# Top-1 routed adaLN block on one core: last steps of three engines in another order, a fifth product bank, one blank tail for each row load

## Chip, cores and metric

The kernel runs on one core of one Trainium2 chip. The metric is the device time of one execution in microseconds; the median of several runs is what two kernels are compared by. A profiled execution of the kernel before gives the trace that is read here.

## Reference

Eight batch elements of 512 tokens with 128 features go through one block with adaptive layer norm: single-head causal attention with rotary embedding, and a feed-forward part that adds a shared SwiGLU to a routed one, in which each token goes to the one of 32 experts that its router logits choose. Cut to what matters:

```python
h = layernorm(x) * (1 + ca) + sa
x = x + ga * attention(h)
h = layernorm(x) * (1 + cb) + sb
shared = swiglu(h, sg, su, sd)
logits = h @ gate_w
e = argmax(logits); score = sigmoid(max(logits))
routed = swiglu(h * score, rg[e], ru[e], rd[e])   # tokens sorted by expert
return x + gb * (shared + routed)
```

## The kernel before

**First part: the batch elements.** `batches` runs steps in which each engine works on several of the eight elements at once (attention of one, layer norm of the next, routing and shared feed-forward of the two before). What the steps leave over for the last elements stands in a function `drain` of each engine, in an order that is written out by hand. The change is there. `last` is element 7, `last + -1` element 6. For one element the steps that matter are:

- `second_t` (TensorE, line 771) transposes the normalised rows that VectorE's `normalise` made; `second_out` (ScalarE, 1111) brings them out as `ht2` with the modulation; `route` (TensorE, 778) makes the router's logits from `ht2`.
- `choose` (VectorE, 1411) finds the expert and the one-hot rows; `sigmoid_exp` (ScalarE, 1130) and `score_of` (VectorE, 1428) make the score; `rank` (TensorE, 796) and `ranks_out` (VectorE, 1434) make each token's place among the rows of its expert.
- `rows_again` (TensorE, 789) turns `ht2` back to rows, and `scaled_out` (ScalarE, 1134) writes them, times the score, beside the token.
- `shared_up` n = 0 to 3 (TensorE, 806), `shared_tanh` (ScalarE, 1142) and `shared_act` (VectorE, 1455) are the shared SwiGLU in quarters; `half_down` (TensorE, 837) makes its output for half of an element, and `gated_out` (VectorE, 1473) adds that to the tokens. For element 7 `shared_tanh` applies Silu itself, which needs another function table.
- `scatter` (GpSimd, 600) sends a quarter of an element's tokens (128 rows of 385 numbers) to their places in `sorted_rows` in DRAM. Quarters 0 and 2 of elements 6 and 7 wait for the `gated_out` of their half; quarter 0 also for `scaled_out` and `ranks_out`.

All products of the drain that are read by other engines use four PSUM banks in rotation (`DRAIN_USES`, `DRAIN_BANKS`, lines 120 to 123): a bank is written again when the semaphore `q_out` says that its last product has been read. `BY` is the bank of the attention values, free in the drain after `attention_out` of element 7.

**Second part: the experts.** After the last scatter has landed, SyncE (lines 504 to 540) loads the sorted rows, expert by expert: 32 blocks of 128 rows, then 8 overflow blocks of two 64-row pieces. The overflow pieces have ends ("tails") without tokens, which are blanked in DRAM by a copy of 64 blank rows to an address that was computed on the chip and is read from `tail_row` into registers of SyncE's sequencer (`TENSOR_LOAD`, then a copy whose address is such a register). Block e's load is followed, for e = 7 to 14, by the blanking of two tails:

```python
for e in range(E):
    load_first(e)
    if e == TAILS_FROM - 1:
        sp.wait_ge(expert_done, EXPERT_STEPS)
    if TAILS_FROM - 1 <= e < TAILS_FROM - 1 + PARTS[1] - E:
        k = E + e - (TAILS_FROM - 1)
        blank_tails(pieces_in(k), pieces_in(k + 1))
load_overflow(E, PARTS[1])
```

For each block TensorE transposes the rows (`rows_turned`, 962), multiplies with the expert's up weights (`expert_up`, 989), and two blocks later with its down weights (`expert_down`, 1021); ScalarE and VectorE do the activation and the gate, GpSimd scatters 128 output rows for each block. At the change between the parts VectorE sorts (`sort`, 1540) and TensorE multiplies without use (`stay_awake`, 845) while it waits.

Of the kernel before, what the change touches and what calls it, by code (L numbers as in the profile page):

```python
# [27 lines left out]
NB = 8  # L28
T = 512
TILES = T // P  # L30
HEADS = 16
HEAD_D = D // HEADS
E = 32
F = 256
FC = F // P
# [69 lines left out]
def in_order(step, drain=()):  # L105
# [13 lines left out]

DRAIN_USES = [  # L120
    ("down", LAST - 2), ("s0", LAST - 1), ("s1", LAST - 1), ("s2", LAST - 1), ("s3", LAST - 1), ("down0", LAST - 1),
    ("s0", LAST), ("down1", LAST - 1), ("s1", LAST), ("s2", LAST), ("s3", LAST), ("down0", LAST), ("down1", LAST)]
DRAIN_BANKS = [0, 1, 2, 3]

LAYER_NORMS = in_order(lambda b: [(1, b - 1), (0, b + 2)], [(1, LAST)])

# [30 lines left out]
def block_program(nc, x, w_q, w_k, w_v, gate_w, sg_w, su_w, sd_w, rg_w, ru_w, rd_w, c, wmod, table, sel, out):  # L157
    with ExitStack() as ctx:
# [3 lines left out]
        def sem(name):  # L162
            return ctx.enter_context(nc.semaphore(name))
# [174 lines left out]
        norm2_done = sem("norm2_done")  # L338
        t_full = [sem("t_full0"), sem("t_full1")]
        t_out = [sem("t_out0"), sem("t_out1")]  # L340
        q_full = [sem(f"q_full{n}") for n in range(4)]
        q_out = [sem(f"q_out{n}") for n in range(4)]
        rot_done = sem("rot_done")
        s_full = sem("s_full")
        max_done = sem("max_done")
# [34 lines left out]
        c_dout = sem("c_dout")  # L380
        unsorted = [sem(f"unsorted{n}") for n in range(4)]
        BT = bank[0:2]
        BQ = bank[2:6]
        BS = bank[4:6]
        BY = bank[6]
        BR = bank[7]
# [42 lines left out]
        def pieces_in(end):  # L429

            return PIECES * (end - E)
# [25 lines left out]
        def _(sp):  # L457
# [61 lines left out]
            def blank_tails(first, end):  # L519

                for row in row_starts(mybir.EngineType.SP, tail_row, first, end - first):
                    sp.dma_start(sorted_rows[bass.ds(row, PIECE)], sorted_rows[0:PIECE]).then_inc(tails_kept, 16)  # L522
# [10 lines left out]
            for e in range(E):  # L533
                load_first(e)
                if e == TAILS_FROM - 1:
                    sp.wait_ge(expert_done, EXPERT_STEPS)
                if TAILS_FROM - 1 <= e < TAILS_FROM - 1 + PARTS[1] - E:
                    k = E + e - (TAILS_FROM - 1)
                    blank_tails(pieces_in(k), pieces_in(k + 1))
            load_overflow(E, PARTS[1])  # L540

            def landed(end):
# [125 lines left out]
        def _(pe):  # L668
# [29 lines left out]
            def product_bank(kind, b):  # L698

                bk, before = product_of(kind, b)  # L700
                if before:
                    pe.wait_ge(q_out[bk], before)
                elif bk >= 2:
                    pe.wait_ge(exp_done, NB * TILES)
                return BQ[bk], q_full[bk]

# [208 lines left out]
            def drain():  # L915

                last = At(LAST)
                values(last, 1)
                probs_turned(last, 2)
                route(last + -1)  # L920
                probs_turned(last, 3)
                values(last, 2)
                values(last, 3)
                rank(last + -1)
                shared_down(last + -2)
                shared_up(last + -1, 0)
                rows_again(last + -1)
                shared_up(last + -1, 1)
                shared_up(last + -1, 2)
                second_t(last)  # L930
                shared_up(last + -1, 3)
                route(last)
                half_down(last + -1, 0)
                rows_again(last)
                shared_up(last, 0)
                rank(last)
                half_down(last + -1, 1)
                shared_up(last, 1)
                shared_up(last, 2)
                shared_up(last, 3)  # L940
                half_down(last, 0)
                half_down(last, 1)
# [10 lines left out]
            table_rows()  # L953
            stay_awake(AWAKE_AFTER_TABLE)

            for n in range(4):
                pe.wait_ge(q_out[n], products_in(n))
            for n in range(2):
                pe.wait_ge(t_out[n], uses_of_bank(T_USES, n))
# [98 lines left out]
        def _(act):  # L1058
# [133 lines left out]
            def drain():  # L1192

                last = At(LAST)
                scaled_out(last + -2)
                exponentials(last, 2)
                probs_out(last, 1)
                shared_tanh(last + -2, 2)
                second_out(last + -1)
                exponentials(last, 3)  # L1200
                shared_tanh(last + -2, 3)
                probs_out(last, 2)
                probs_out(last, 3)
                shared_tanh(last + -1, 0)
                sigmoid_exp(last + -1)
                shared_tanh(last + -1, 1)
                scaled_out(last + -1)
                shared_tanh(last + -1, 2)
                second_out(last)
                shared_tanh(last + -1, 3)  # L1210
                sigmoid_exp(last)
                scaled_out(last)

                for n in range(2 * FC):
                    shared_tanh(last, n)

            gates_out(0)

# [77 lines left out]
        def _(dve):  # L1296
# [298 lines left out]
            def drain():  # L1595
# [11 lines left out]
                attention_out(last)  # L1607
                statistics(last, 1)
                gated_out(last + -2, "down", 0, TILES)
                shared_act(last + -1, 0)  # L1610
                normalise(last, 1)
                ranks_out(last + -1)
                score_of(last + -1)
                shared_act(last + -1, 1)
                shared_act(last + -1, 2)
                choose(last)
                gated_out(last + -1, "down0", 0, TILES // 2)
                score_of(last)
                shared_act(last + -1, 3)
                ranks_out(last)  # L1620
                gated_out(last + -1, "down1", TILES // 2, TILES)
                shared_act(last, 0)
# [87 lines left out]
```

## Time and profile before

| | |
|---|---|
| median of 3 runs | 264.53 us (263.94 to 265.03) |
| profiled execution: time | 263.04 us |
| profiled execution: span, first to last instruction | 261.2 us |
| mean granted TensorE clock | 0.975 |
| busy in the span: TensorE, its weight loads, VectorE | 89%, 70%, 70% |
| ScalarE, GpSimd | 42%, 46% |
| share of the chain that ended last: TensorE, SyncE's queue, VectorE, issue | 68%, 8%, 8%, 5% |

The chain that ended last is followed back from the last instruction, at each step to what released it. In the first 171 us and from 207 us on it lies nearly all on TensorE. Between them it leaves TensorE, for VectorE, GpSimd and then SyncE's queue. The drain runs from about 151 to 180 us, the blocks of the experts from 183 to 234 us, the overflow blocks from there to the end.

### The profile page before, as it was taken

How to read it: one execution, taken by the hardware profiler on the slowest of the kernel's cores; microseconds unless marked ns; L12 is line 12 of the kernel's file. 1: busy time of each engine (PE TensorE's matmuls, PEld its weight loads, DVE VectorE, ACT ScalarE, POOL GpSimd, SP SyncE). 2: the span in 40 equal slices, each digit the busy share in tenths (PEclk: the TensorE clock that was granted, in tenths of full speed). 3: DMA queues.
4: the chain of work that ended last, by engine and by line, in shares of the span. 5: the costliest groups of instructions: out<-in, count | busy, mean ns of one | idle time of the engine just before them, and what ended most of it. 6: DMA issues, size and time to landing. Idle time of an engine off the chain costs nothing.

```text
span 261.2 us, 5156 instructions
## 1 busy us (share of the span) xinstructions
PE 231.6 (89%) x1538; PEld 183.7 (70%) x1538; DVE 182.9 (70%) x648; ACT 109.5 (42%) x307; POOL 119.0 (46%) x142
## 2 busy tenths in 40 slices
PE   1689999999999999999999995888997799999940
PEld 1434775868968878779688794863897699986620
DVE  2632479899999999999888997756365366664530
ACT  2025344447245443472472724510444365534710
POOL 1322353432340572582544867362076355775550
PEclk9997799999999999999999999999999999999995
DMA  6999999999200011010113942134766796531000
GB/s 156 314 338 358 341 296 348 348 307 324 84 0 3 13 64 49 30 64 30 62 63 92 307 167 91 63 131 161 239 176 194 212 358 213 151 105 37 15 18 9
DMA packets 31259, 41.32 MB, mean 158 GB/s; under 512 B 3884, under 2 KB 26424, under 8 KB 31224
## 3 DMA queue, kind: packets, MB, share of 16 engines
q1 hardware_dynamic: 27896, 32.49, 41.4%
q0 software_dynamic: 3328, 8.41, 9.1%
q8 instruction: 16, 0.26, 0.5%
q14 instruction: 19, 0.16, 0.2%
HBM read 25.98 MB, written 17.01 MB: 165 GB/s over the span
## 4 chain that ended last, share of the span: by engine, by line
PE 68%; SPq 8%; DVE 8%; issue 5%; DMA 3%; ACT 3%; POOL 2%; POOLq 0%; ACTq 0%; DVEq 0%
PE bank L724 11%; PE bank L813 8%; PE bank L767 7%; PE bank L998 6%; PE bank L745 6%; PE bank L833 5%; SPq L522 4%; PE bank L1030 4%; PE bank L1006 3%; PE bank L754 3%; SPq L516 3%; PE bank L731 3%; PE bank L785 2%; PE bank L687 2%; SPq L440 2%
## 5 line engine op out<-in xcount | busy, mean ns | idle before, releaser
L660 POOL DMA_INDIRECT out<-tok x40 | 39.3, 983 | 37.3 <-DVE tok L1658 30.2
L597 POOL TENSOR_TENSOR arena<-arena 128x512 f32<-128x512 f32 x16 | 20.3, 1267 | 46.6 <-issue 36.9
L611 POOL DMA_INDIRECT sorted_rows<-tok,pos_all x32 | 32.0, 1001 | 13.3 <-issue 7.2
L724 PE MATMUL bank<-arena,w_qk 128*128 128x512 f32 x64 | 35.4, 661 | 1.2 <-ACT arena L1079 0.9
L1647 DVE TENSOR_TENSOR tok<-tok,bank 128x256 f32<-128x256 f32 x40 | 16.8, 420 | 27.7 <-PE bank L1030 14.2
L998 PE MATMUL bank<-tok,w_gu 128*128 128x128 f32 x256 | 33.9, 276 | 0.6 <-ACT tok L1280 0.6
L813 PE MATMUL bank<-ht,w_sgu 128*128 128x256 f32 x128 | 32.4, 380 | 0.0
L998 PEld LDWEIGHTS bank<-tok,w_gu 128*128 128x128 f32 x256 | 31.1, 192 | 1.0 <-issue 0.5
L1389 DVE TENSOR_TENSOR arena<-bank,tab 128x512 f32<-128x512 f32 x32 | 21.7, 678 | 7.2 <-PE bank L724 7.1
L767 PEld LDWEIGHTS bank<-arena 128*128 128x128 f32 x160 | 21.3, 191 | 7.2 <-issue 6.5
L1285 ACT ACTIVATE tok<-bank 128x256 f32<-128x256 f32 x40 | 15.3, 384 | 23.1 <-PE bank L998 18.3
L745 PE MATMUL bank<-arena 128*128 128x128 f32 (+3 forms) x64 | 23.5, 454 | 0.3 <-ACT arena L1090 0.3
L813 PEld LDWEIGHTS bank<-ht,w_sgu 128*128 128x128 f32 x128 | 22.0, 191 | 1.9
L767 PE MATMUL bank<-arena 128*128 128x128 f32 x160 | 21.9, 275 | 0.0
L1108 ACT COPY arena<-bank 128x128 f32<-128x128 f32 (+3 forms) x32 | 13.8, 431 | 15.4 <-PE bank L754 15.4
L1090 ACT ACTIVATE arena<-bank,neg_max 128x128 f32<-128x128 f32 (+3 forms) x32 | 16.9, 529 | 7.7 <-DVE neg_max L1397 7.6
L1030 PE MATMUL bank<-arena,tok 128*128 128x128 f32 x128 | 19.7, 277 | 0.0
L1280 ACT COPY tok<-bank 128x128 f32<-128x128 f32 x40 | 10.6, 267 | 19.8 <-PE bank L966 18.1
L1397 DVE TENSOR_REDUCE neg_max<-bank 128x1 f32<-128x128 f32 (+3 forms) x32 | 15.4, 483 | 3.9 <-PE bank L747 3.8
L724 PEld LDWEIGHTS bank<-arena,w_qk 128*128 128x128 f32 x64 | 11.3, 206 | 9.1 <-issue 3.7
L1030 PEld LDWEIGHTS bank<-arena,tok 128*128 128x128 f32 x128 | 16.9, 192 | 0.8 <-issue 0.8
L575 POOL TENSOR_TENSOR rstd<-var_eps,minus_half 128x4 f32<-128x4 f32 x16 | 16.6, 1040 | 1.3
(154 smaller groups left out, 447.6 us busy)
## 6 DMA issues: line engine op xcount, KB each, us to landing
sorted_rows<-w_gu SPq DMA_DIRECT2D x1, 6352.5 KB, 23.9
tok<-sorted_rows SPq DMA_DIRECT2D x32, 192.5 KB, 4.4
w_gu<-in_L_ffn_routed_gate_w SPq DMA_DIRECT2D x4, 1024.0 KB, 13.5
w_gu<-in_L_ffn_routed_up_w SPq DMA_DIRECT2D x4, 1024.0 KB, 12.1
tok<-in_L_attn_x SPq DMA_DIRECT2D x8, 256.0 KB, 5.2
sorted_rows<-sorted_rows SPq DMA_DIRECT2D x16, 96.2 KB
tok<-sorted_rows SPq DMA_DIRECT2D x16, 96.2 KB
out<-tok POOLq DMA_INDIRECT x40
```

Source lines behind the costliest of these rows:

```text
L597: nc.gpsimd.tensor_tensor(qkt[:, b.k % 2, m], rope_parts[:, 2 * m], rope_parts[:, 2 * m + 1], ALU.add).then_inc(rot_done, 1)
L611: nc.gpsimd.indirect_dma_start(out=sorted_rows, out_offset=bass.IndirectOffsetOnAxis(ap=pos_all[:, b.k, j:j + 1], axis=0), in_=tok[:, b.k, ...
L660: nc.gpsimd.indirect_dma_start(out=out_rows, out_offset=bass.IndirectOffsetOnAxis(ap=rows_in[:, o.k % RING, C_NUM:C_NUM + 1].bitcast(I32), ...
L724: nc.tensor.matmul(to[:, :], w_qk[:, n], ht[:, b.k % 2], start=True, stop=True).then_inc(full, 1)
L745: nc.tensor.matmul(BS[j % 2][:, 0:(j + 1) * P], qkt[:, b.k % 2, 0, j * P:(j + 1) * P], qkt[:, b.k % 2, 1, 0:(j + 1) * P], start=True, stop ...
L767: last = nc.tensor.matmul(BY[:, j * D:(j + 1) * D], probs_t[:, j % 2, k], values_of[:, b.k % 2, k], start=(k == 0), stop=(k == j))
L813: last = nc.tensor.matmul(to[:, gu * T // 2:(gu + 1) * T // 2], w_sgu[:, gu, ch * P:(ch + 1) * P], ht2[:, b.k % 2, half * T // 2:(half + 1 ...
L998: last = nc.tensor.matmul(to[:, n * P:(n + 1) * P], w_gu[:, b.k, n * P:(n + 1) * P], rows_t[:, b.k % 2], start=True, stop=True)
L1030: last = nc.tensor.matmul(RD[b.k % 2][:, 0:D], r_act_t[:, b.k % 3, ch], w_down[:, b.k, ch], start=(ch == 0), stop=(ch == FC - 1))
L1090: nc.scalar.activation(probs[:, j % 2, 0:(j + 1) * P], BS[j % 2][:, 0:(j + 1) * P], ACT.Exp, bias=neg_max[:, j:j + 1], scale=1.0, accum_ou ...
L1389: V.tensor_tensor(rope_parts[:, n], BQ[bk][:, :], sines if n % 2 else cosines, ALU.mult).then_inc(q_out[bk], 1)
L1647: V.tensor_tensor(dest, r_silu[:, b.k % 2], RU[b.k % 3][:, F:2 * F], ALU.mult).then_inc(c_act, 1)
```

## The change

Three things are changed, and none of them changes what is computed.

- **Banks**: the bank of the values becomes the fifth bank in the rotation of the drain, and the order of the uses changes in one place (`s1` of element 7 ahead of `down1` of element 6). The first use of the new bank waits for `attention_out` of element 7.
- **Order**: the drains of TensorE, ScalarE and VectorE are written in another order. GpSimd's is left as it is.
- **Tails**: one blank tail follows each of 16 row loads (e = 7 to 22), with one register load each, in place of two tails after each of 8.

```diff
 DRAIN_USES = [
     ("down", LAST - 2), ("s0", LAST - 1), ("s1", LAST - 1), ("s2", LAST - 1), ("s3", LAST - 1), ("down0", LAST - 1),
-    ("s0", LAST), ("down1", LAST - 1), ("s1", LAST), ("s2", LAST), ("s3", LAST), ("down0", LAST), ("down1", LAST)]
-DRAIN_BANKS = [0, 1, 2, 3]
+    ("s0", LAST), ("s1", LAST), ("down1", LAST - 1), ("s2", LAST), ("s3", LAST), ("down0", LAST), ("down1", LAST)]
+DRAIN_BANKS = [0, 1, 2, 3, 4]
...
-        BQ = bank[2:6]
+        BQ = bank[2:7]
...
-                if TAILS_FROM - 1 <= e < TAILS_FROM - 1 + PARTS[1] - E:
-                    k = E + e - (TAILS_FROM - 1)
-                    blank_tails(pieces_in(k), pieces_in(k + 1))
+                n = e - (TAILS_FROM - 1)
+                if 0 <= n < pieces_in(PARTS[1]):
+                    blank_tails(n, n + 1)
...
                 if before:
                     pe.wait_ge(q_out[bk], before)
+                elif bk == 4:
+                    pe.wait_ge(x2_done, NB)
...
                 shared_up(last + -1, 3)
+                half_down(last + -1, 0)
                 route(last)
-                half_down(last + -1, 0)
+                shared_up(last, 0)
                 rows_again(last)
-                shared_up(last, 0)
+                shared_up(last, 1)
                 rank(last)
                 half_down(last + -1, 1)
-                shared_up(last, 1)
                 shared_up(last, 2)
...
                 shared_tanh(last + -1, 1)
-                scaled_out(last + -1)
                 shared_tanh(last + -1, 2)
                 second_out(last)
+                scaled_out(last + -1)
                 shared_tanh(last + -1, 3)
                 sigmoid_exp(last)
-                scaled_out(last)
 
-                for n in range(2 * FC):
-                    shared_tanh(last, n)
+                shared_tanh(last, 0)
+                shared_tanh(last, 1)
+                scaled_out(last)
+                shared_tanh(last, 2)
+                shared_tanh(last, 3)
...
                 gated_out(last + -2, "down", 0, TILES)
+                score_of(last + -1)
                 shared_act(last + -1, 0)
                 normalise(last, 1)
+                shared_act(last + -1, 1)
                 ranks_out(last + -1)
-                score_of(last + -1)
-                shared_act(last + -1, 1)
+                gated_out(last + -1, "down0", 0, TILES // 2)
+                choose(last)
                 shared_act(last + -1, 2)
-                choose(last)
-                gated_out(last + -1, "down0", 0, TILES // 2)
+                shared_act(last + -1, 3)
                 score_of(last)
-                shared_act(last + -1, 3)
                 ranks_out(last)
                 gated_out(last + -1, "down1", TILES // 2, TILES)
```

The lists of `q_full` and `q_out` and the final wait of TensorE on them grow from four to five. Two lines are added ahead of TensorE's functions, so the line numbers behind line 703 differ by 2 to 4.

What the order of the instructions becomes is shown at three places. **VectorE in the drain**, from the `gated_out` of element 5 on (line 1479 before, 1483 now; bank3 and bank4 are `s0` and `s1` of element 6). Before:

```order
L1479 TENSOR_TENSOR tok<-tok,bank2 128x4x128
L1463 SCALAR_TENSOR_TENSOR sh_silu<-sh_tanh,bank3 128x256
L1470 SCALAR_TENSOR_TENSOR sh_act_t<-sh_silu,bank3 128x256
L1377 TENSOR_SCALAR normed2<-tok,mean_var,rstd 128x128 x4
L1437 TENSOR_TENSOR ranks<-bank7,ranks 128x160
L1441 TENSOR_TENSOR own_rank<-ranks,onehot 128x128
L1444 TENSOR_REDUCE rank_own<-own_rank 128x4
L1447 TENSOR_SCALAR past_first<-rank_own 128x4
L1450 SCALAR_TENSOR_TENSOR past_first<-past_first,first 128x4
L1453 TENSOR_TENSOR pos_all<-past_first,rank_own 128x4
L1430 TENSOR_SCALAR top_den<-top_exp 128x4
L1432 RECIPROCAL score<-top_den 128x4
```

Now:

```order
L1483 TENSOR_TENSOR tok<-tok,bank2 128x4x128
L1434 TENSOR_SCALAR top_den<-top_exp 128x4
L1436 RECIPROCAL score<-top_den 128x4
L1467 SCALAR_TENSOR_TENSOR sh_silu<-sh_tanh,bank3 128x256
L1474 SCALAR_TENSOR_TENSOR sh_act_t<-sh_silu,bank3 128x256
L1381 TENSOR_SCALAR normed2<-tok,mean_var,rstd 128x128 x4
L1467 SCALAR_TENSOR_TENSOR sh_silu<-sh_tanh,bank4 128x256
L1474 SCALAR_TENSOR_TENSOR sh_act_t<-sh_silu,bank4 128x256
L1441 TENSOR_TENSOR ranks<-bank7,ranks 128x160
```

The two instructions of the score stand ahead of the activation and of the normalising, and the second quarter's activation ahead of the ranks.

**TensorE in the drain**, from `second_t` of element 7 to the first product of `rank` (lines 775 and 799 before, 777 and 801 now). Before:

```order
L775 MATMUL bank0<-tab,normed2 128x128 x4
L813 MATMUL bank2<-ht2,w_sgu 128x256 x2
L785 MATMUL bank7<-w_router,ht2 128x32 x4
L833 MATMUL bank3<-arena,sh_act_t 128x128 x4
L793 MATMUL bank1<-tab,ht2 128x128 x4
L813 MATMUL bank4<-ht2,w_sgu 128x256 x2
L799 MATMUL bank7<-onehot,upper_b 128x160
```

Now:

```order
L777 MATMUL bank0<-tab,normed2 128x128 x4
L815 MATMUL bank6<-ht2,w_sgu 128x256 x2
L835 MATMUL bank2<-arena,sh_act_t 128x128 x4
L787 MATMUL bank7<-w_router,ht2 128x32 x4
L815 MATMUL bank3<-ht2,w_sgu 128x256 x2
L795 MATMUL bank1<-tab,ht2 128x128 x4
L815 MATMUL bank4<-ht2,w_sgu 128x256 x2
L801 MATMUL bank7<-onehot,upper_b 128x160
```

The first half of element 6's shared output (line 835) stands ahead of the logits (787), two quarters of element 7 stand ahead of the ranks, and bank6 is the bank of the values.

**SyncE's queue**, from the first eight row loads on (516 the row load, 440 the register load, 522 the tail). Before:

```order
L516 DMA tok<-sorted_rows 128x385 x8
L440 TENSOR_LOAD tail_row
L522 ISA
L522 DMA sorted_rows<-sorted_rows 16x1540
L522 ISA
L522 DMA sorted_rows<-sorted_rows 16x1540
L516 DMA tok<-sorted_rows 128x385
```

Now:

```order
L516 DMA tok<-sorted_rows 128x385 x8
L440 TENSOR_LOAD tail_row
L522 ISA
L522 DMA sorted_rows<-sorted_rows 16x1540
L516 DMA tok<-sorted_rows 128x385
```

The round of five instructions between two row loads becomes one of three, and there are 16 such rounds in place of 8.

## Rows read from the trace of the kernel before

**Rows 1.** Chain that ended last, around the last scatter: start us, us, what.

```profile
172.21 0.43 DVE tok L1479
177.23 2.76 DMA sorted_rows<-tok,pos_all
```

**Rows 2.** The same chain, SyncE's queue, from the ninth load to the sixteenth.

```profile
186.11 0.58 SPq L516
...
202.33 0.57 SPq L516
202.94 0.47 SPq L440
203.58 0.54 SPq L522
204.30 0.52 SPq L522
204.87 2.59 DMA tok<-sorted_rows
```

**Rows 3.** Timeline of TensorE, blocks: start, us, instruction [idle before <- releaser].

```profile
193.11 0.27 PE L966 MATMUL bank<-tab,tok 128*128 128x128 f32 x1
...
197.97 1.16 PE L998 MATMUL bank<-tok,w_gu 128*128 128x128 f32 x8 [0.24 <-ACT tok L1280]
...
207.51 0.33 PE L966 MATMUL bank<-tab,tok 128*128 128x128 f32 x1 [0.86 <-DMA tok<-sorted_rows]
...
219.17 0.27 PE L966 MATMUL bank<-tab,tok 128*128 128x128 f32 x1
```

**Rows 4.** Timeline of VectorE in the drain.

```profile
158.19 1.11 DVE L1377 TENSOR_SCALAR normed<-tok,mean_var,rstd 128x128 f32<-128x128 f32 x4
...
164.48 0.29 DVE L1414 TENSOR_REDUCE top_logit<-bank 128x4 f32<-128x128 f32 x1 [0.93 <-PE bank L785]
...
165.99 0.42 DVE L1479 TENSOR_TENSOR tok<-tok,bank 128x256 f32<-128x256 f32 x1
166.32 0.16 DVE L1430 TENSOR_SCALAR top_den<-top_exp 128x4 f32<-128x4 f32 x1
...
166.61 0.39 DVE L1463 SCALAR_TENSOR_TENSOR sh_silu<-sh_tanh,bank 128x256 f32<-128x256 f32 x1
...
167.38 0.32 DVE L1437 TENSOR_TENSOR ranks<-bank,ranks 128x160 f32<-128x160 f32 x1
...
168.85 0.41 DVE L1479 TENSOR_TENSOR tok<-tok,bank 128x256 f32<-128x256 f32 x1
```

**Rows 5.** Timeline of ScalarE in the drain.

```profile
157.26 0.20 ACT L1132 ACTIVATE top_exp<-top_logit 128x4 f32<-128x4 f32 x1
...
162.51 0.81 ACT L1079 ACTIVATE ht<-bank,mod_cols 128x512 f32<-128x512 f32 x1
...
167.95 1.28 ACT L1151 ACT_TABLE_LOAD   x1
```

**Rows 6.** Timeline of TensorE in the drain.

```profile
159.35 0.66 PE L775 MATMUL bank<-tab,normed 128*128 128x128 f32 x4 [0.25 <-DVE normed L1377]
159.85 1.03 PE L813 MATMUL bank<-ht,w_sgu 128*128 128x256 f32 x4
163.37 1.08 PE L785 MATMUL bank<-w_router,ht 128*128 128x32 f32 x8 [2.49 <-ACT ht L1079]
164.28 1.14 PE L833 MATMUL bank<-arena,sh_act_t 128*128 128x128 f32 x8
```

**Rows 7.** Timeline of GpSimd: quarter 0 of element 7.

```profile
173.44 0.96 POOL L611 DMA_INDIRECT sorted_rows<-tok,pos_all  x1 [1.48 <-DVE tok L1479]
```

**Rows 8.** Register loads of SyncE by line: ns min/median/max, first and last start.

```profile
L440 SPq TENSOR_LOAD <-tail_row x8: 471/479/684, 183.7 to 202.9; - x8
L440 SPq TENSOR_LOAD <-first_row x8: 468/478/681, 214.6 to 228.3; - x8
L547 SPq TENSOR_LOAD <-used_pieces x1: 275/275/275, 230.1 to 230.1; - x1
```

More of the change, by code:

```diff
@@ L340, in block_program @@
         t_out = [sem("t_out0"), sem("t_out1")]
-        q_full = [sem(f"q_full{n}") for n in range(4)]
-        q_out = [sem(f"q_out{n}") for n in range(4)]
+        q_full = [sem(f"q_full{n}") for n in range(5)]
+        q_out = [sem(f"q_out{n}") for n in range(5)]
         rot_done = sem("rot_done")
@@ L954, in _ @@
             stay_awake(AWAKE_AFTER_TABLE)
-            for n in range(4):
+            for n in range(5):
                 pe.wait_ge(q_out[n], products_in(n))
```

## Prediction, made before the changed kernel was run

> **What bounds the kernel now.** I read the chain of waits that ended last first, then the timelines of the engines that it passes through. On the chain, around 172 to 180 us, see that TensorE has left it: VectorE's last but one `gated_out` ends at 172.64, and the last scatter is issued at 177.23 and lands 2.76 later, at 179.99 [rows 1]. GpSimd began element 7 at 173.44, 0.80 after that `gated_out` [rows 7], so its scatters go out every (177.23 - 173.44) / 3 = 1.26. SyncE may load rows only after that landing. Then see in the chain on SyncE that the row loads e = 8 to 15 are issued at 186.11 to 204.87, seven rounds of 2.68 on average; an undisturbed one (202.33 to 204.87) takes 2.54, and its load lands after 2.59 [rows 2]. Last see in TensorE's timeline that the blocks need less than that: from e = 15 to 23 it turns the rows every (219.17 - 207.51) / 8 = 1.457, but block 15 waited 0.86 for its rows [rows 3]. So two things stand in the way between the parts: the last scatter, and the rate at which SyncE issues. The change touches both. The profiled execution took 263.04 with a span of 261.2; the median of the runs is 264.53. I make the sum on the trace and take it off the median. A difference under 0.5% (1.3 us) counts as no change.
>
> **Drain: scores, layer norm, logits.** `score_of` of element 6 now waits ahead of the first quarter's activation. ScalarE's exponential ends at 157.46 [rows 5]; the score takes 0.29 (166.32 to 166.61) and an activation 0.77 (166.61 to 167.38) [rows 4], so `normalise` starts at 158.6 and not at 158.19, and what is behind it is 0.4 late. `second_t` then runs 159.75 to 160.4 (159.35 and 0.66 [rows 6]). What is gained comes next: `scaled_out` of element 6 no longer stands ahead of `second_out`, which took 0.81 from 162.51 on [rows 5] and now runs 160.45 to 161.25. TensorE by then does quarter 3 (160.25, 1.03) and `half_down` (1.14), both now ahead of `route` [rows 6]; the second quarter's activation, which `half_down` needs, is done at 158.6 + 1.11 + 0.77 = 160.5, in time. With the overlap of neighbours, `route` starts at about 162.2, ends 1.08 later at 163.3, and not at 164.45.
>
> **Drain: ranks, tokens, scatter.** VectorE then does `choose` (164.48 to 165.99: 1.51), two activations (0.77 each), the score (0.29), `ranks_out` (167.38 to 168.85: 1.47) and `gated_out` (0.41) [rows 4]: 163.3 + 1.51 + 1.54 + 0.29 + 1.47 + 0.41 = 168.5, against 169.26. Quarter 2 of element 6 may go out 0.80 later, at 169.3. After it six scatters stand back to back: the last at 169.3 + 5 x 1.26 = 175.6, against 177.23, a gain of **1.6**. GpSimd is what is late next: element 7 would be ready for quarter 0 at about 171.7 (estimate, from the same durations), just when GpSimd gets there (171.8). If either is later, this gain shrinks one for one. The bounds: nothing (the 0.4 grows and `route` does not move), and 1.9 (VectorE's own gain, if GpSimd kept up).
>
> **Costed at nothing.** The fifth bank: its first use waits for `attention_out` of element 7, which stands ahead of all that rows 4 show, so it is done; what it gives is that quarter 3 needs no bank of element 5. The table load for Silu (1.28 [rows 5]) moves ahead of `scaled_out` of element 7: it starts when the third quarter's activation is read, about 165.6, and VectorE is not ready for element 7 before 168.5, so 2.9 us cover it; without that cover it would cost up to 1.28. The sort starts earlier by about what the scatters gain, and SyncE needs its table only after eight loads.
>
> **Tails.** A round loses one tail, 203.58 to 204.30, 0.72 [rows 2], and comes to 1.82. It also loads one register instead of two. On SyncE a load of two values took 0.479 and one of one value 0.275 [rows 8]; I take 0.275, since it is the same instruction on the same engine, and get 1.62. As bound stands the price of two values, 1.82. The rounds before had 0.14 above the undisturbed one; with that it is 1.76. There are now 16 rounds. Load 8 goes out at 186.11 - 1.6 - 0.72 - 0.20 = 183.6, load 23 at 183.6 + 15 x 1.76 = 210.0, and lands 2.59 later, at **212.6**. TensorE unhindered would turn block 8 at 193.11, and block 23 at 193.11 + 15 x 1.457 = 214.97; about 0.4 is lost at block 10, where it waits for ScalarE (0.24 of it shows as idle [rows 3]), a wait that stays. Less 1.6 that is **213.8**. So rows are there 1.2 ahead of TensorE, and TensorE is the bound. Block 23 was at 219.17: the gain at this place is **5.4**, of which 1.6 come from the drain and 3.8 from waits for rows that go.
>
> **What follows block 23.** Seven more blocks at the same pace, then the overflow blocks. Load 23 was issued at about 204.87 + 8 x 0.57 = 209.4 and is now at 210.0, so the overflow loads, which began with the register load at 214.6 [rows 8], start 0.6 later, while block 32 is wanted 5.4 earlier than 219.17 + 9 x 1.457 = 232.3. That leaves over 10 us for a round and a landing [rows 2]. They wait for all tails, whose last is issued before load 23. Nothing is given back.
>
> **Sum.** 264.53 - 5.4 = **259.1** (span 255.8).
>
> **Rivals.**
> - *A register load has a fixed price, and SyncE stays the bound.* For it: none of the 16 loads of two values took less than 0.468, and only one row has one value [rows 8]. Against it: that row is on the same queue. Rounds of 1.82 + 0.14: load 8 at 183.8, load 23 at 213.2, landed at 215.8; the gain is 3.4 and the time 261.1. The Trainium skill ("DMA: Bandwidth & Descriptors", Latency and other measured facts) speaks for this rival and further: it puts a floor of about 600 ns under a `tensor_load` and has loads unrolled to amortize it, which is the reverse of one load for each tail. The row of 0.275 here contradicts that floor; by it, as an estimate, a round would be 2.1 and the time 263.
> - *The drain gains nothing.* VectorE gets to the ranks no sooner, because the score's wait holds the layer norm or the logits come late. Then only the waits for rows go: 3.8, and 260.7. For it: 0.4 is lost for certain at the start; against it: `second_out` stood behind a wait for the score that is gone.
> - *Slower: SyncE stalls in each round.* The sequencer's rounds are now twice as many, and each register load is a trip that can be slow (up to 0.684 [rows 8]). Block 23 comes later than before when load 8 + 15 rounds + 2.59 pass 219.17, that is from rounds of 2.2 on. Were one round as far above its 1.62 as the mean round with two tails is (2.68 - 1.82 = 0.86), it would be 2.48: load 23 at 220.8, landed at 223.4, 4.2 late: 268.7. For it: the loads of two values have such outliers in both groups of eight; against it: the seven rounds together were only 0.98 above seven undisturbed ones.
> - *Faster blocks are given back* by another limit, such as output rows that land late or overflow rows: no change, 264.5. For it: nothing has yet been tried at this pace through blocks 12 to 15; against it: blocks 15 to 23 ran at 1.457 with the same work on all engines [rows 3].
>
> **How the numbers follow.** My forecast has 0.60, with 258.0 to 260.4 as its own range (drain gain from 0.6 to 1.9, and half a per cent between measurements). SyncE stays the bound: 0.17. The drain gains nothing: 0.13. Slower: 0.04. Given back: 0.06. The first three hold 0.90 and lie between 258.0 and 261.9 with their bounds; that is the range, since some of each falls outside. Faster by over 0.5% (below 263.2) are the first three but for a few hundredths: 0.88; same 0.07; slower 0.05.
>
> **What the profile of after would show.** Right: TensorE has no wait for rows at blocks 12 to 23; rounds on SyncE of 1.6 to 1.8, with register loads near 0.28; `route` of element 7 ends about 1.2 earlier; the last scatter is issued at 175.6 and follows five others without a gap. Wrong would be: register loads of 0.48 and waits for rows at blocks 16 to 23 (the first rival); a last scatter at 177 (the second); a wait of VectorE for the score's exponential that holds `normalise` by more than 0.4; or blocks that turn slower than every 1.457 with rows long there.

## The result: 257.54 us, and the profile after

The changed kernel took **257.54 us** (median of 6 runs, 256.5 to 258.0) against 264.04 for the kernel before, run beside it (6 runs, 263.62 to 265.03): a ratio of 0.9748, 95% interval 0.9718 to 0.9777. The prediction was 259.1, with a range from 258.0 to 261.9: the direction and the two mechanisms held, and the gain, 6.5 us, lies above the forecast 5.4 and the time 0.46 below the range. The profiled execution after took 256.51, with a span of 254.6. Medians are over all runs, while ratios leave out the five runs that fell in a slower state of the chip (three of `e4_before_again`, one of `e8_awake0`, one of the kernel before beside e5 to e8).

What the sum spoke of can be read off the same views; this execution reached the drain 0.59 earlier, and of each difference between clock times that much is not counted as the change's. On TensorE's timeline, blocks of the experts (answers to [rows 3]):

```profile
180.61 0.38 PE L968 MATMUL bank<-tab,tok 128*128 128x128 f32 x2
...
190.54 0.27 PE L968 MATMUL bank<-tab,tok 128*128 128x128 f32 x1
...
195.46 1.16 PE L1000 MATMUL bank<-tok,w_gu 128*128 128x128 f32 x8 [0.30 <-ACT tok L1284]
...
212.84 0.27 PE L968 MATMUL bank<-tab,tok 128*128 128x128 f32 x1
...
227.94 0.43 PE L1008 MATMUL bank<-w_gu,tok 128*64 x1 [0.34 <-DVE tok L1651]
```

No wait for rows is left; the wait for ScalarE at block 10, which the prediction kept, is there with 0.30. Block 8, which was at 193.11, is at 190.54, and block 23 at 212.84 and not at 219.17. SyncE's queue (answers to [rows 2] and [rows 8]: loads 8 to 11 of its timeline, a slow round between loads 12 and 13, load 23; then its register loads by line, with minimum, median and maximum in ns):

```profile
182.43 0.57 SPq L516 DMA_DIRECT2D tok<-sorted_rows  x1
183.48 0.57 SPq L522 DMA_DIRECT2D sorted_rows<-sorted_rows  x1
184.10 0.58 SPq L516 DMA_DIRECT2D tok<-sorted_rows  x1
185.16 0.53 SPq L522 DMA_DIRECT2D sorted_rows<-sorted_rows  x1
185.74 0.57 SPq L516 DMA_DIRECT2D tok<-sorted_rows  x1
186.79 0.53 SPq L522 DMA_DIRECT2D sorted_rows<-sorted_rows  x1
187.36 0.57 SPq L516 DMA_DIRECT2D tok<-sorted_rows  x1
...
189.04 0.58 SPq L516 DMA_DIRECT2D tok<-sorted_rows  x1
...
191.35 0.57 SPq L516 DMA_DIRECT2D tok<-sorted_rows  x1
...
208.72 4.43 SPq L516 DMA_DIRECT2D tok<-sorted_rows  x9
```

```profile
L440 SPq TENSOR_LOAD <-tail_row x16: 264/276/514, 181.0 to 207.5; - x16
L440 SPq TENSOR_LOAD <-first_row x8: 466/477/624, 213.3 to 226.6; - x8
```

A load of one value takes 276 ns at the median, one of two values still 477. An undisturbed round takes 1.64 (forecast 1.62); load 8 at 182.43 and load 23 at 208.72 stand 15 rounds of 1.753 on average apart (forecast 1.76). The drain on GpSimd (answers to [rows 1] and [rows 7]), and the two additions on VectorE that its scatters wait for:

```profile
168.00 0.96 POOL L611 DMA_INDIRECT sorted_rows<-tok,pos_all  x1 [2.88 <-DVE tok L1483]
169.27 0.96 POOL L611 DMA_INDIRECT sorted_rows<-tok,pos_all  x1 [0.30 <-issue]
170.88 0.96 POOL L611 DMA_INDIRECT sorted_rows<-tok,pos_all  x1 [0.66 <-issue]
...
174.67 0.97 POOL L611 DMA_INDIRECT sorted_rows<-tok,pos_all  x1 [0.30 <-issue]
```

```profile
167.31 0.41 DVE L1483 TENSOR_TENSOR tok<-tok,bank 128x256 f32<-128x256 f32 x1
...
169.66 0.42 DVE L1483 TENSOR_TENSOR tok<-tok,bank 128x256 f32<-128x256 f32 x1 [0.67 <-PE bank L835]
```

The last scatter is at 174.67 and not at 177.23. Quarter 2 of element 6 (168.00) follows the end of its addition (167.72) by 0.28, and quarter 0 of element 7 (170.88) follows its own (170.08) by 0.80. The chain that ended last now passes from VectorE's sort to TensorE without a step on GpSimd or SyncE:

```profile
177.83 0.17 DVE tail_col L1588
178.04 0.38 PE bank L856 x2
178.42 0.22 PE bank L857 x2
178.64 0.22 PE bank L858 x2
178.86 1.91 PE bank L851 x4
180.92 0.27 ACT tok L1284
```

SyncE's queue, 8% of the chain before, has 0% of it now. L851 is `stay_awake`, matmuls whose results nobody reads ("filling matmuls" below).

**How the traces are laid side by side.** Executions differ by up to 2.8 us in when they reach the reciprocal `row_inv`, early in the drain, and no experiment touches the part ahead of it. So times are taken from its start (153.75 in the trace of before, 153.16 in that of after):

| from `row_inv` to | before | after | gain |
|---|---|---|---|
| the last scatter | 23.48 | 21.51 | 1.97 |
| the first rows turned on TensorE | 29.42 | 27.45 | 1.97 |
| the overflow blocks | 80.58 | 74.78 | 5.80 |

The drain gave 1.97, and the stage from the first rows to the overflow blocks, 51.16 before and 47.33 after, gave 3.83.

### The profile page after: what moved, and what is told of

Its sections match the earlier page's. It is cut to its first block, busy times and chain, and to the rows that moved or that the text cites. A ratio compares the mean times of both kernels' runs of the same rounds, so it can differ in the third digit from the quotient of the medians.

```text
span 254.6 us, 5164 instructions
## 1 busy us (share of the span) xinstructions
PE 229.9 (90%) x1538; PEld 182.7 (72%) x1538; DVE 182.6 (72%) x648; ACT 109.1 (43%) x307; POOL 119.0 (47%) x142
## 4 chain that ended last, share of the span: by engine, by line
PE 76%; DVE 11%; issue 4%; ACT 2%; DMA 1%; POOL 1%; ACTq 1%; POOLq 0%; SPq 0%; DVEq 0%
PE bank L726 12%; PE bank L1000 11%; PE bank L815 8%; PE bank L769 7%; PE bank L747 6%; PE bank L1032 5%; PE bank L835 5%; PE bank L1008 3%; PE bank L756 3%; PE bank L787 2%; PE bank L733 2%; PE bank L687 2%; PE bank L968 2%; DMA w_gu<-in_L_wmod 1%; PE bank L777 1%
## 5 line engine op out<-in xcount | busy, mean ns | idle before, releaser
L1155 ACT ACTIVATE sh_tanh<-bank 128x256 f32<-128x256 f32 x28 | 10.7, 384 | 15.5 <-PE bank L815 15.4
```

## The experiments

Each ratio is to the kernel before, run in the same series on the same chip. "Drain" is from `row_inv` to the last scatter, "stage" from the first rows turned to the overflow blocks.

**Each part alone.** `e1_tails_only` is the kernel before with this edit; `e2_drain_only` is the change without it.

```
-                if TAILS_FROM - 1 <= e < TAILS_FROM - 1 + PARTS[1] - E:
-                    k = E + e - (TAILS_FROM - 1)
-                    blank_tails(pieces_in(k), pieces_in(k + 1))
+                n = e - (TAILS_FROM - 1)
+                if 0 <= n < pieces_in(PARTS[1]):
+                    blank_tails(n, n + 1)
```

> The kernel before with only the tails changed (one after each of 16 loads). Terms as read from the two traces: block 0 starts where it did, the waits for rows at blocks 12 to 15 go, 3.8 us: 1.4% under the kernel before, ratio 0.9856, block 23 turned 3.8 earlier counted from the last scatter's landing. Rival, that the tails bring more than the waits they remove (overflow rows, output rows): 4.5 to 6.5 us, ratio under 0.983. Rival, that without the drain's change the rows are later than TensorE and waits remain: under 3 us.

> The changed kernel with the tails as before (two after each of eight loads). Terms as read: the last scatter lands 2.0 to 2.1 earlier counted from the start of the drain, SyncE's rounds of 2.54 and more bound the blocks again, so the whole gains what the landing gains: 2.0 us, ratio 0.992. Rival, that the blocks' start is set by the sort and not by the landing, makes no difference here, as block 15 waits for rows in either case. Rival, that the drain's order brings more than its scatters show: over 2.8 us, ratio under 0.989.

Tails alone: 259.8, ratio 0.9862 (0.9833 to 0.989), drain 23.48 as before, stage 47.38 with no wait for rows. Drain alone: 261.86, ratio 0.9921 (0.99 to 0.9942), drain 21.52, stage 51.93, with five waits for rows, the first and the last of them:

```profile
195.77 0.33 PE L968 MATMUL bank<-tab,tok 128*128 128x128 f32 x1 [0.46 <-DMA tok<-sorted_rows]
...
205.50 0.33 PE L968 MATMUL bank<-tab,tok 128*128 128x128 f32 x1 [0.91 <-DMA tok<-sorted_rows]
```

So the two places are separate: each part moves its own and leaves the other's. In this execution the drain alone kept 1.18 of its 1.96 at the overflow blocks (79.40 from `row_inv`); the rest went into longer waits for rows.

**Both again, and before again**, no edit:

> The changed kernel unchanged, for the spread and for the sum of the parts on one chip. If the two parts add, 3.8 + 2.0 = 5.8 us, ratio 0.978; if something comes only from both together, 6.5 us and more, ratio 0.975 or less.

> The kernel before against itself, for the spread: ratio 1.000 with an interval of some 0.3%. If the start of the program differs between executions by itself (as the granted clock in the first 33 us of the two traces suggests), this trace reaches the drain's first instruction at another time than the first trace of the same kernel, by up to 0.6 us.

The change repeated at 257.27, ratio 0.9748 (0.9728 to 0.9769); before at 264.08, 0.9989 (0.9959 to 1.0019). Each trace had a surprise. The change's stage took 48.17, with a wait for rows that the first trace lacks:

```profile
211.69 0.33 PE L968 MATMUL bank<-tab,tok 128*128 128x128 f32 x1 [0.17 <-DMA tok<-sorted_rows]
```

And the drain of before took 24.36 and not 23.48: in the windows of its TensorE (the third value from the end of a row is the granted clock) the clock falls behind the wait of 2.48 for `ht`, a wait that the change shortens:

```profile
162.82 1.08 PE L785 MATMUL bank<-w_router,ht 128*128 128x32 f32 x8 [2.48 <-ACT ht L1079]
163.73 1.70 PE L833 MATMUL bank<-arena,sh_act_t 128*128 128x128 f32 x8
```

```profile
160.00:164.00 4.00, 1.52 (x12) 1.18 (x11) 2.16 (x9) 2.36 (x7) 1.92 (x2) 1.00 0.41 150
164.00:168.00 4.00, 4.00 (x22) 3.58 (x22) 2.75 (x10) 1.86 (x6) 0.99 (x2) 0.57 0.01 2
```

`half_down` on L833 takes 1.70, against 1.14 in [rows 6] for the same eight matmuls: a granted clock of 0.57 is a stretch spent mostly at 1.2 GHz, the lower level.

**The gap filled.** `e5_filled_gap` is before with two groups of filling matmuls in that wait:

```
                 shared_up(last + -1, 3)
+                stay_awake(2)
                 route(last)
```

> The kernel before with two matmuls without use (as in the stay_awake it already has) put ahead of the logits of element 7, where TensorE waits 2.5 us. Theory of the clock: the granted clock falls after that wait in part of the executions (0.53 in 164 to 166 us of the second trace of the kernel before, with the products there nearly twice as long and the last scatter 0.9 later), and the change gains by closing the wait. Then this is faster by 0.4 to 0.9 us, ratio 0.9966 to 0.9985, its trace has a clock of 1.00 from 160 to 170 us, and it has fewer late runs. Rival, that the surplus over the terms is chance between runs: ratio 1.000, and late runs as before.

The wait fell from 2.49 to 0.78, the drain stayed at 23.48 and the clock at 1.00; the time was 263.93, ratio 0.9995 (0.9969 to 1.0021). The gain that the theory of the clock forecast isn't seen, though the interval reaches the upper part of it.

**The fifth bank taken back.**

```
-DRAIN_BANKS = [0, 1, 2, 3, 4]
+DRAIN_BANKS = [0, 1, 2, 3]
```

> The changed kernel with four banks in the drain's rotation. The prediction costs the fifth bank at nothing: then same as the changed kernel, ratio 0.975 to the kernel before. Theory from its trace: the second quarter of element 7 would need the bank of the third quarter of element 6, which is read at 164.8, while TensorE gets there at 163.7; the ranks stand behind it, so ranks and the last scatter come 0.3 to 0.6 later: ratio 0.977.

258.5, ratio 0.9797 (0.9763 to 0.9831); the drain took 22.51, the first rows came 28.44 after `row_inv`. Without the bank VectorE waits for the ranks' matmul, and the addition for the first half of element 7 comes late too:

```profile
166.73 0.33 DVE L1441 TENSOR_TENSOR ranks<-bank,ranks 128x160 f32<-128x160 f32 x1 [0.35 <-PE bank L803]
...
171.08 0.42 DVE L1483 TENSOR_TENSOR tok<-tok,bank 128x256 f32<-128x256 f32 x1 [1.18 <-PE bank L835]
```

So in the change's order taking the bank back costs 1.0 of the drain's 1.97, about twice what was expected.

**The score behind the layer norm again** (`score_of` of element 6 moved two lines down), and **no filling matmuls between the sort and the first block**:

```
-AWAKE_BEFORE_TABLE, AWAKE_AFTER_TABLE = 6, 2
+AWAKE_BEFORE_TABLE, AWAKE_AFTER_TABLE = 6, 0
```

> The changed kernel with the score of element 6 behind the layer norm of element 7 on VectorE. In its trace VectorE waits 0.50 for the exponential of the score ahead of the activation and the layer norm. Without that the layer norm, the logits and the scatters come 0.36 earlier: 0.3 us under the changed kernel, ratio 0.9735, and the last scatter is issued 21.2 after the start of the attention's output where it was 21.5. Rival, that the score is then late for the scaled rows of element 6: no gain.

> The changed kernel without the two matmuls without use behind the table. Theory: since the loads go out earlier, the start of the blocks hangs on the sort, the table and these matmuls (1.75 us up to 180.61) and not on the landing of the rows (first load issued at 177.29); without them block 0 starts when its rows land, 0.1 to 0.9 earlier, and the whole gains as much where TensorE is the bound afterwards: ratio 0.972 to 0.9745. Rival, that the rows land at just that time, or SyncE's loads bound blocks 20 to 23: no gain, 0.975.

The score later: drain 21.08, 0.43 shorter, first rows 27.01; but 257.77, ratio 0.9766 (0.9738 to 0.9795), no better than the change. In this trace the gain was lost in the stage, 48.11, with a wait for rows of 0.32 at 212.01, as in that of e3. Without the filling matmuls: 258.37, ratio 0.9772 (0.9733 to 0.981). TensorE came to the first rows 0.68 earlier (26.77) and had to wait for them, and then its first blocks ran in part at the lower clock; the windows are those of 178 to 186:

```profile
180.19 0.73 PE L968 MATMUL bank<-tab,tok 128*128 128x128 f32 x2 [1.07 <-DMA tok<-sorted_rows]
180.94 1.60 PE L1000 MATMUL bank<-tok,w_gu 128*128 128x128 f32 x8
```

```profile
178.00:182.00 4.00, 2.50 (x15) 1.79 (x16) 0.89 (x5) 0.53 (x2) 0.00 (x0) 0.93 0.75 209
182.00:186.00 4.00, 4.00 (x25) 3.82 (x25) 0.84 (x2) 1.35 (x5) 0.00 (x0) 0.64 0.88 285
```

The stage took 49.10, so the overflow blocks came 75.87 after `row_inv`, against 74.78 and 75.63 in the two traces of the change. What the chain shows as 1.91 us of idle work pays for itself in these traces; the intervals of the times overlap.

**Why 0.28 and 0.80.** Quarter 2 of element 6 has one wait; quarter 0 has three: for the scaled rows, the ranks and the addition. `e9_wait_order` lists the addition's wait first, by which, on the expectation below, it becomes the one that the scatter itself carries; `e12_two_waits` leaves the order and drops the wait for the ranks for elements 6 and 7.

```
 def scatter(b, j):
+    if j == 0 or (j == 2 and b.k >= HALVED):
+        bk, before = product_of(down_uses(b, j), b)
+        pool.wait_ge(q_out[bk], before + 1)
     if j == 0:
         bk, before = use_of("h2", b)
         pool.wait_ge(t_out[bk], before + 1)
         pool.wait_ge(pos_done, b.k + 1)
-    if j == 0 or (j == 2 and b.k >= HALVED):
-        bk, before = product_of(down_uses(b, j), b)
-        pool.wait_ge(q_out[bk], before + 1)
```

> The change, with the waits of GpSimd's scatter of quarter 0 listed in the reverse order: the wait for the value's addition (gated_out) becomes the one that the scatter itself carries, and the two for the ranks and for the scaled rows come ahead of it as waits of their own. In every trace with the change's drain or the old one, quarter 0 of element 7 goes out 0.80 to 0.81 after the end of gated_out, and quarter 2 of element 6, which carries one wait alone, 0.28 after. Theory: the difference of 0.52 is spent on the waits behind the one that ends last. Then quarter 0 of element 7 follows the scatter before it with a gap of about 0.30, at 170.5 instead of 170.88 on the clock of the after trace, and the last scatter stands 21.15 behind the start of row_inv instead of 21.51 or 21.52; the time falls by at most 0.35 us, and by nothing where the row loads bind instead. Rival: the 0.80 belongs to quarter 0 in another way (the descriptors of the element's rows): still 0.80, last scatter 21.51, no change.

> The change, with one of the three waits of quarter 0's scatter left out for elements 6 and 7 (the one for the ranks, which the value's addition follows on the same engine, so that the other wait covers it). Theory of e9: each wait behind the one that ends last costs half of the 0.52, so quarter 0 of element 7 goes out about 0.54 after gated_out, not 0.80; last scatter 21.25 behind row_inv. Rival: 0.80 as before, or 0.28 at once.

With the order changed, quarter 0 of element 7 goes out 0.46 behind its addition (171.02 to 171.48), with the gap of a scatter that waits for nothing, and the drain takes 21.17; quarter 2's scatter is on record as waiting for ScalarE's scaled rows, long done, so the name is not to be trusted there:

```profile
168.95 0.96 POOL L611 DMA_INDIRECT sorted_rows<-tok,pos_all  x1 [3.10 <-ACT tok L1140]
170.22 0.96 POOL L611 DMA_INDIRECT sorted_rows<-tok,pos_all  x1 [0.30 <-issue]
171.48 0.96 POOL L611 DMA_INDIRECT sorted_rows<-tok,pos_all  x1 [0.30 <-issue]
```

With two waits it still goes out 0.79 behind (170.13 to 170.92), drain 21.51. So it is not a price for each wait (three and two give the same), but goes by which one is listed last. What fits is that a late wait that stands ahead of the scatter by itself costs about half a microsecond, and one that the scatter carries doesn't; no view shows which wait it carries. The Trainium skill ("Perfetto Trace Analysis", Identifying Dependency Chains) says that an instruction that waits on several engines may get semaphore instructions of their own ahead of it; the two runs agree with that, and put 0.34 at least (0.80 less 0.46) on where the late wait stands. In time, e9 made 257.32, ratio 0.9753 (0.9708 to 0.9798): the same as the change, and its first rows came 27.57 after `row_inv`, no sooner than the change's 27.45. The chain of the change's trace says why: the sort and the matmuls behind it start the blocks, not the last scatter.

**The tails spread.** `e10_spread` puts a tail behind two of three row loads; `e11_all_three` adds e9's order and e7's place of the score.

```
                 n = e - (TAILS_FROM - 1)
-                if 0 <= n < pieces_in(PARTS[1]):
-                    blank_tails(n, n + 1)
+                if n >= 0 and n % 3 < 2:
+                    n = 2 * (n // 3) + n % 3
+                    if n < pieces_in(PARTS[1]):
+                        blank_tails(n, n + 1)
```

> The change, with the 16 single tails put behind two of three row loads (loads 7, 8, 10, 11, 13, 14 and so on, the last behind load 29 or 30) instead of behind each of loads 7 to 22. In the after trace SyncE's round is 1.64 and TensorE's block 1.45, so that the lead of the rows shrinks by 0.19 in each block up to load 23, and two of three other traces of that tail scheme show a wait for rows of 0.17 and 0.32 at the block turned at about 212. Theory: the lead is then used up in some executions, and this costs up to 0.8 us (blocks to overflow 47.33 us without the wait, 48.17 and 48.11 with it). With the mean round at (2 x 1.64 + 0.57) / 3 = 1.28, the lead grows instead: no wait for rows in the trace, 47.33 to 47.4 from the first rows turned to the overflow blocks, and a median 0.2 to 0.6 us below the change's. Rival: the later tails delay the overflow rows or the loads of blocks 24 to 31, and a wait appears there: same or slower.

> The change with the score of element 6 behind the layer norm again, the order of quarter 0's waits of e9 and the tails of e10. Theory: the earlier drain (0.44 by the score, whose gain was seen in the drain of its own run, 21.08 against 21.51, and was gone at the overflow blocks, where the rows came late) now reaches the end, since the rows keep their lead: last scatter about 20.7 to 20.8 behind row_inv (0.3 and 0.44 of it may overlap, so 20.7 to 21.1), overflow blocks 47.4 behind the first rows, and 0.6 to 1.2 us less than the change: 256.3 to 256.9. Rival: the block start is bound by the sort and TensorE's filling matmuls, or the rows land no earlier: nothing gained beyond e10.

The lead of the rows shrinks faster than the expectation of e10 has it, by about 0.27 in each block (rounds of 1.753 and blocks of 1.487 on average from 8 to 23). Spread: 256.92, ratio 0.9724 (0.9688 to 0.9761), stage 47.45, no wait for rows. All three: 257.03, ratio 0.9735 (0.9699 to 0.9771), drain 20.73, first rows 27.12, stage 47.47. The trace of e10 is as its theory says, and so is the drain of e11; but of the 0.78 that e11 takes from the drain only 0.33 reach the first rows and 0.19 the overflow blocks (74.59), and its time missed the forecast of 256.3 to 256.9. Both medians are the lowest, but the intervals overlap the change's, so that either beats it isn't shown.

**Is the trace of before a typical one?** Four more profiles of before, and two more of the filled gap, with the expectations below (those of x2 to x4 and of x6 repeat the first of their set).

> The kernel before, unchanged. Six runs of it had a median 1.0 above the execution that the sum was made against (264.04 to 263.04), and the sum's gain of 5.4 was taken off the median. Theory: the execution profiled first was one of the shorter ones; others lose up to 0.9 us in the drain (row_inv to the last scatter 23.5 or 24.4) where the granted clock falls after TensorE's wait of 2.5 us for ht, as in one of the three traces so far with that wait, and the stage from the first rows to the overflow blocks varies from 50.9 to 51.9 with SyncE's stalls. Then of the traces of this series some show 24.4 with a granted clock below 0.7 at 164 to 168, and the median from row_inv to the overflow blocks is above the 80.6 of the first trace by 0.3 or more. Rival: the first trace is typical (80.6, 23.5, clock 1.00), and the 0.7 lies elsewhere.

> The kernel before with two groups of filling matmuls in TensorE's wait of 2.5 us for ht, as in e5, whose trace showed no fall of the granted clock, and whose time was that of before within its interval. Of six traces of the kernel before, three now show the fall (drain 24.36 to 24.38 and 81.9 to 82.2 from row_inv to the overflow blocks, against 23.48 and 80.5). Theory: the wait brings the fall about, so no fall here: 23.48 and 80.5. Rival: what falls has another cause: 24.4 and about 82 in some of the traces.

| kernel, trace | start of `row_inv` | drain | stage | to the overflow blocks | granted clock, 166 to 168 us |
|---|---|---|---|---|---|
| before, the first | 153.75 | 23.48 | 51.16 | 80.58 | 1.00 |
| x1, x2 (before) | 153.55, 153.89 | 23.48 | 51.09, 51.13 | 80.51, 80.54 | 1.00 |
| e4, x3, x4 (before) | 153.21, 153.37, 153.21 | 24.36, 24.36, 24.38 | 51.57, 51.66, 51.84 | 81.87, 82.23, 82.16 | 0.62, 0.50, 0.50 |
| e5, x5, x6 (gap filled) | 153.62, 155.86, 153.91 | 23.48 | 50.88, 51.60, 50.99 | 80.57, 81.01, 80.40 | 1.00 |
| the change, e3, e12 | 153.16, 153.15, 153.22 | 21.51, 21.52, 21.51 | 47.33, 48.17, 47.34 | 74.78, 75.63, 74.79 | 1.00 |

Three of the six executions of before show the fall of the clock, and from `row_inv` to the overflow blocks they are 1.55 longer (means 82.09 and 80.54). Over x1 to x4 the median is 81.35, 0.77 above the first trace, as x1's theory has it. All ten traces with the change's drain order, its variants among them, keep 1.00 there. With the old drain order the three that began the drain before 153.4 show the fall, and the four that began at 153.55 or later (e1 among them) don't; with the change's order six began at 153.42 or earlier, and none shows it. So the fall was seen only with the old order, and there only after an early start; up to 168 us the longest waits of TensorE's drain are 0.70 and 0.84 with the change and 1.09 in its variants. Whether filling matmuls would do the same is not told by the traces with the gap filled, since all of them began at 153.6 or later.

## Why the prediction was right, and where it was not

The time lies 0.46 below the range and 1.56 below the forecast. About 0.5 of this is the median that the gain was taken from, 0.4 a drain that gave more than the sum had, and 0.7 what the medians gained beyond the two traces.

**Right: the tails.** The term was 3.8, the stage gave 3.83 (3.78 by the tails alone, and 2.99 in e3's trace). The register load was taken at 0.275 from one row and is 0.276; the mean round came to 1.753 for 1.76; rows are there ahead of TensorE, which is the bound, and the blocks behind block 12 turn every 1.45. The rival of a fixed price falls with the register load's own row. With it falls the floor of about 600 ns that the Trainium skill ("DMA: Bandwidth & Descriptors", Latency and other measured facts) puts under a `tensor_load`: 16 loads here took 264 to 514 ns. SyncE did not stall in each round, though single rounds did (2.31 from 189.04 to 191.35, and three of 1.88 to 2.11, where the others take 1.62 to 1.68), and that rival has its grain of truth: the lead of the rows shrinks from block to block, and e3 and e7 show it used up near 212 us.

**Right: the place of the drain's gain.** `route` goes first and the ranks, tokens and scatters follow, and all of the gain arrives at the first rows. The table load stayed covered, and nothing was given back behind block 23.

**Wrong: the drain's size, 1.6, which measured 1.97, above even its upper bound of 1.9.** The failed step is "Quarter 2 of element 6 may go out 0.80 later, at 169.3. After it six scatters stand back to back", and with it "GpSimd is what is late next". The 0.80 is quarter 0's, read from [rows 7]; quarter 2 took 0.28. In the clock of the trace of before (0.59 later) its addition ended at 168.31 where the sum had 168.5, and it went out at 168.59 and not at 169.3. So GpSimd was free early, and it was VectorE's addition for element 7 that came last: quarter 0 then had a gap of 0.66 ahead of it, 0.36 above the usual 0.30, and the last scatter came at 175.26 where the forecast is 175.6. That addition ended 18.89 behind `row_inv` before (172.64, [rows 1]) and 16.92 after, and this 1.97 is the whole gain of the last scatter. The fifth bank, "costed at nothing", was there in time, as said, but it does more than free quarter 3 from element 5's bank: 1.0 of the 1.97 hangs on it, by e6. This is no part of the miss, since the sum held no wait for a bank.

**Wrong: one execution taken for all.** "I make the sum on the trace and take it off the median" subtracts the 5.4 of one trace from the median of three runs. That median was 264.53, and with three more runs it is 264.04, so 0.49 of the miss was there before any step; 5.4 off 264.04 would have been 258.6, inside the range. And in three of six traces of before the clock falls behind a wait that the change shortens; the trace that the sum was made on was one of the others. To the overflow blocks, all counted from the program's start, the two kinds of start of before stand at 235.35 and 234.27 (means of the last table), the change's early starts at 227.98 (the first trace and e12, without e3 and its wait for rows) and e9, which began late, at 229.04. That makes 7.4 between the early and 5.2 between the late ones, an estimate of 6.3 with half of each (6.2 with e3), against 6.5 between the medians. The prediction had no term for the granted clock: its [rows 6] show the wait of 2.49, but the trace that they come from doesn't show what it cost in other executions. That the clock makes up the 0.7 is argued from the traces and not shown in time. The time saved by the ratio, less the gain of the trace from `row_inv` to the overflow blocks, is 0.9 for the drain alone and -0.1 for the tails alone, which speaks for it; the filled gap, which closes the wait in the old order, has 0.1, which speaks against; and each interval is about 0.6 to 0.8 wide to either side.

**Open.** Why the fall came after early starts alone, whether a filled gap prevents it, how much of the 0.7 is the clock's, and whether the products of the two parts' ratios (0.9862 x 0.9921 = 0.9784) and the ratio of both (0.9748) differ by more than their intervals, are not settled.

## What to carry to other kernels

Before a delay from a wait to the next instruction is carried from one place to another, look at which of several waits ends last and where it is listed; listing it first took 0.34 at least off one scatter here, though nothing off the time. A sum from one trace holds for the executions that look like it: profile the kernel before several times, and give a long idle stretch of TensorE a term or at least a rival of its own. Where one queue issues loads among other work, spread the other work to the pace of the consumer, and count the lead at the last load, not only at the first.

## What was unexpected of the hardware

A TENSOR_LOAD on SyncE's queue goes by its values: 276 ns for one, 477 for two. TensorE's granted clock was at 1.00 through a wait of 2.5 us and fell behind it to 0.50 to 0.62 (166 to 168 us) in three executions and not in three others of one program, and eight matmuls took 1.70 where they take 1.14. Without filling matmuls it fell to 0.64 at the start of the blocks, behind waits of 1.26 and 1.07. A scatter on GpSimd followed the value it waits for by 0.28 or by 0.80, and at least 0.34 of the difference went with the order in which its waits are listed.
